# Unread products in four of TensorE's waits: around the gate mix, in the second layer's filling, at the change of token halves

## The chip, the cores and the metric

The kernel runs on all eight NeuronCores of one Trainium2 chip, each with its own row of the batch; the cores exchange nothing. The time is that of the slowest core, in device microseconds. TensorE (PE in the rows) multiplies, VectorE (DVE), ScalarE (ACT) and GpSimd (POOL) do the rest, SyncE (SP) starts most transfers. TensorE's clock has two levels, 2.4 GHz (granted clock 1.00 in the rows) and 1.2 GHz (0.50).

## The reference

Four blocks, each of the form x = x + layernorm(block(layernorm(x))), on 512 tokens by 128 values per core.

- Layer 0 attention: 16 heads of 8 values in a local window of 128, plus a branch over 64 pooled latents; a sigmoid gate mixes the two (`mixed = gate * local + (1 - gate) * remote`), and the output projection follows. This mix is "the mix" below.
- Layer 0 MLP: 128 to 512 to 128, weights rounded to -1, 0, 1.
- Layer 1 attention: 16 heads of 64 values, RMS norm of queries and keys, rotary embedding, causal softmax over blocks of 256 tokens, output projection.
- Layer 1 MLP: 8 experts of width 512, the best two of each token combined.

## The kernel before

Every engine has its own instruction stream, written out by hand in program order; semaphores tie them together (`pe.wait_ge(sem, n)` holds TensorE until the count is reached). Within a stream nothing is reordered, so what stands behind a wait waits too. All times are set by these orders; there is no planner.

`keep_clock_up(n, bk, weights, moving)` (line 798) issues n products of `ident_b` with 512 columns of `masks_b` into the PSUM bank `bk`. Nothing reads them; the bank must be free at that point. The kernel before uses it at the start, ahead of the mix (8 products into bank 6, line 1013), through the layer norms (`keep_clock_through`, line 1024: 8, 4 and 3 products) and inside the first MLP.

Around the mix TensorE turns the last heads, adds the output bias (`bias_rows(1, ...)`), issues the 8 products, waits for VectorE's two gate parts (`mix_ready`), turns the mixed rows (4 transposes, line 1016), waits for ScalarE's copy of them (`mixT_ready`), multiplies by `out_w`, and then goes on to the bias of the MLP and the 15 products of `keep_clock_through(1)`.

The layer 1 attention runs in 8 rounds: four quads of heads for the first token half (256 tokens), then four for the second. `project` makes queries (kind 0), keys (1) and values (2) of a round, VectorE, ScalarE and GpSimd normalise and rotate them, `turn_part` (line 1085) turns them (4 transposes, line 1094, into bank 7), `rows1` (line 1130) makes the scores whose row maxima VectorE takes (`unit_max`), `turn_max1` (line 1154) turns the maxima, `columns` makes the transposed scores, ScalarE exponentiates, VectorE takes the low halves of the weights (`low_weights`, which counts up `lo1`), `values1` multiplies by the values. The stages of several rounds are interleaved in one loop, `for s in range(-FILL, ROUNDS + 2)` (line 1250). The steps before round 0 are the filling: there the first three rounds are projected into banks 6, 0 and 2 and little else is to be done. `rows1(4, ...)` are the first scores of the second half, of which each round has four units instead of two. Bank pairs 0/1 and 2/3 take turns for `columns`; banks 4 and 5 hold the scores of `rows1`.

Of the kernel before, what the change touches and what calls it, by code (L numbers as in the profile page):

```python
# [52 lines left out]
QUADS = PAIRS // 2  # L53
# [9 lines left out]
FIRST1 = tuple(sum(COUNT1[:r]) for r in range(ROUNDS + 1))  # L63
# [21 lines left out]
def build(nc, ins, out):  # L85
    ctx = ExitStack()
    with ctx:  # L87
        def sb(name, shape, dt=F32):
            return ctx.enter_context(nc.sbuf_tensor(name, shape, dt))
# [15 lines left out]
        ident_b = ident_b_t[:, :]  # L105
        masks_b = sb("masks_b", [P, 768], BF16)
# [112 lines left out]
        def bank(i, n=1):  # L219
            return ps[:, i, :] if n == 1 else ps[:, i:i + n, :].rearrange("p b n -> p (b n)")  # L220
# [144 lines left out]
        def _(pool):  # L365
            def split_chunk(k):
                kind, _, hi, lo = staged_chunk(k)
                pool.wait_ge(slot_loaded[k % 2], 16 * (k // 2 + 1))
                pool.wait_ge(high_loaded[kind], 16)
                if k == QKV_CHUNKS + DOWN_CHUNKS:  # L370
                    pool.wait_ge(b_tr, 2 * ROUNDS)
                pool.tensor_tensor(lo, slots[k % 2], hi, ALU.subtract).then_inc(split, 1)
# [421 lines left out]
        def _(pe):  # L794
            def mm(o, l, r, start=True, stop=True):
                return pe.matmul(o, l, r, start=start, stop=stop, skip_group_check=True)  # L796

            def keep_clock_up(n, bk, weights, moving):

                for _ in range(n):  # L800
                    mm(bank(bk)[:, 0:moving.shape[-1]], weights, moving)
# [8 lines left out]
            def bias_rows(bk, w):  # L810

                mm(rows_of(bk), onesf[0:1, :], w[0:1, :].unsqueeze(1).to_broadcast([1, T, D]), stop=False)
# [197 lines left out]

            pe.wait_ge(loaded["gate"], all_of["gate"])
            bias_rows(1, c["out_b"])
            keep_clock_up(8, 6, ident_b, masks_b[:, 0:512])
            pe.wait_ge(mix_ready, len(GATE_PARTS))
            for t in range(T):
                last = pe.transpose(ps[:, 4, t * P:(t + 1) * P], xn[:, t, :], ident_f)
            last.then_inc(mixT_ps, 1)
            pe.wait_ge(mixT_ready, 1)
            for t in range(T):
                last = mm(ps[:, 1, t * P:(t + 1) * P], mixT[:, t * P:(t + 1) * P], c["out_w"][:, :], start=False)  # L1020
# [64 lines left out]
            def turn_part(r, a):  # L1085

                n = 2 * r + a
                pe.wait_ge(b_zn, n + 1)
                if n:
                    pe.wait_ge(b_lo, n)  # L1090
                for x in range(2):
                    for t in range(HT):
                        col = (HT * x + t) * P
                        last = pe.transpose(ps[:, 7, col:col + P], zn[r % 2][a][:, 256 * t + P * x:256 * t + P * x + P],
                                            ident_f)
                last.then_inc(b_tr, 1)

            def lanes(hh):
                return slice(HD1 * hh, HD1 * hh + HD1)
# [30 lines left out]
            def rows1(r, m):  # L1130

                c = r // QUADS
                u, unit = divmod(m, len(ROW_UNITS[c]))
                pair = 2 * (r % QUADS) + u
                if m:
                    pe.wait_ge(mx1_done, FIRST1[r] + m)
                else:
                    pe.wait_ge(b_hi, 2 * r + 2)
                    if r:
                        pe.wait_ge(nm_ready, r)  # L1140
                    if r > 2:
                        pe.wait_ge(ao_done, 2 * (r - 2))
                for n, (qb, col) in enumerate(ROW_UNITS[c][unit]):
                    w = (qb + 1) * P
                    for hh in range(2):
                        mm(ps[:, 4 + hh, col:col + w], qk1[lanes(hh), pair, 0, 0, qb * P:(qb + 1) * P],
                           qk1[lanes(hh), pair, 1, 0, 0:w], start=n == 0, stop=False)
                for qb, col in ROW_UNITS[c][unit]:
                    w = (qb + 1) * P
                    for hh in range(2):  # L1150
                        last = mm(ps[:, 4 + hh, col + w - P:col + w], ident_b, cmask_rows, start=False)
                last.then_inc(sr1, 1)
# [97 lines left out]
            for s in range(-FILL, ROUNDS + 2):  # L1250
# [7 lines left out]
                for r in rows:  # L1258
                    turn_part(r, 1)
# [7 lines left out]
                for r in rows:  # L1267
                    rows1(r, 0)
# [5 lines left out]
                for r in rows:  # L1274
                    rows1(r, 1)
# [4 lines left out]
                for r in rows:  # L1280
                    if COUNT1[r] > 2:
                        rows1(r, 2)
                for r in turn:
                    turn_part(r, 0)
# [754 lines left out]
```

## Time and profile before

| what | value |
|---|---|
| median of 3 runs | 296.21 us (294.9, 296.21, 296.5) |
| the profiled execution: its own time | 297.5 us |
| span of its slowest core (core 4) | 295.7 us |
| spans of its eight cores | 290.0 to 295.7 us |
| PE busy | 254.3 us (86%) |
| DVE busy | 211.4 us (71%) |
| ACT busy | 176.7 us (60%) |
| POOL busy | 160.7 us (54%) |

The page profiles the slowest core; the trace holds the other cores too, which run the same program on other data. A timeline row gives start, duration, engine, line, operation, operands, how many instructions it merges, and in square brackets the idle time ahead of it with the instruction that ended it. A windows row gives, for a stretch from A to B, the busy time and instruction count of each engine, then the granted clock of TensorE, the share of the DMA engines and GB/s. Line 796 is the helper that issues every matmul, so its operands tell which one it is: `ps<-masks_b,ident_b` with 512 columns are unread products.

### The profile page before, as it was taken

Reading aid. Unit: us, or ns where it says so; the run is one execution under the profiler, and the core shown is the slowest. Engines: PE = TensorE matmul, PEld = TensorE weight load, DVE = VectorE, ACT = ScalarE, POOL = GpSimd, SP = SyncE. Lnnn points to the kernel's source line nnn. Section 1 sums busy time; section 2 is a strip of 40 time slices with the busy share of each in tenths; the row PEclk is TensorE's granted clock in tenths of the full one; section 3 lists DMA queues with packets and bytes.
Section 4 is the critical chain, followed back from the end, with each engine's and each line's share of the span. In section 5 each row is a group of like instructions: output and inputs, shape, how many; then the busy total and the mean of one; then the engine's idle time right before and its main releaser. Section 6 shows DMA issues by size and latency. Waiting matters only on the chain. (4 is left out here: it accounts for less than half of the span.)

```text
span 295.7 us, 7166 instructions; the slowest of 8 cores (290.0 to 295.7 us)
## 1 busy us (share of the span) xinstructions
PE 254.3 (86%) x2831; PEld 187.0 (63%) x2831; DVE 211.4 (71%) x494; ACT 176.7 (60%) x334; POOL 160.7 (54%) x147
## 2 busy tenths in 40 slices
PE   7799896999798657989978787989899999999982
PEld 2345564665345334767756565768888787999981
DVE  5456594538467699999996999664966974669553
ACT  2367935444313473899965797656735569666660
POOL 3244478940000096579999467776603564656562
PEclk9799997999779985799986999999999999999998
DMA  6999944036000000000000003656200000000000
GB/s 154 211 157 170 214 153 142 3 49 95 0 2 0 0 1 3 0 2 2 3 0 2 1 2 101 187 152 204 74 2 3 0 3 3 2 0 3 20 1 18
DMA packets 7489, 15.84 MB, mean 54 GB/s; under 512 B 2048, under 2 KB 4256, under 8 KB 7200
## 3 DMA queue, kind: packets, MB, share of 16 engines
q1 hardware_dynamic: 6320, 10.95, 12.8%
q0 software_dynamic: 432, 3.93, 8.5%
q10 hardware_dynamic: 704, 0.50, 0.8%
q8 instruction: 22, 0.36, 0.5%
q14 instruction: 11, 0.09, 0.1%
HBM read 19.05 MB, written 0.26 MB: 65 GB/s over the span
## 5 line engine op out<-in xcount | busy, mean ns | idle before, releaser
L796 PE MATMUL ps<-region 64*128 64x256 bf16 (+7 forms) x524 | 55.2, 267 | 11.4 <-DVE mxw L1656 7.4
L504 POOL TENSOR_TENSOR region<-stage,region 128x512 bf16<-128x512 f32 x32 | 37.2, 1166 | 36.2 <-ACT region L772 36.2
L796 PE MATMUL ps<-masks_b,ident_b 128*128 128x128 bf16 (+2 forms) x258 | 48.6, 299 | 3.1 <-DVE mv L1370 1.9
L796 PE MATMUL ps<-xh,gu_b 128*128 128x256 bf16 x384 | 48.1, 273 | 0.8 <-DVE stage L1865 0.6
L796 PEld LDWEIGHTS ps<-region 64*128 64x128 bf16 (+3 forms) x524 | 30.2, 98 | 25.5 <-DVE mxw L1656 9.3
L1865 DVE TENSOR_TENSOR stage<-region,ps 128x256 f32<-128x256 f32 x64 | 26.2, 417 | 19.6 <-ACT region L778 18.0
L796 PEld LDWEIGHTS ps<-xh,gu_b 128*128 128x128 bf16 x384 | 36.0, 98 | 5.9 <-DVE stage L1865 2.4
L796 PEld LDWEIGHTS ps<-masks_b,ident_b 128*128 128x128 bf16 x258 | 20.8, 103 | 24.8 <-issue 13.9
L778 ACT ACTIVATE region<-ps 128x256 f32<-128x256 f32 x64 | 24.2, 384 | 16.7 <-PE ps L796 16.2
L1656 DVE TENSOR_REDUCE mxw<-ps 128x2 bf16<-128x512 f32 (+3 forms) x32 | 25.6, 823 | 5.3 <-PE ps L796 5.1
L457 POOL TENSOR_TENSOR stage<-gu_b,csq 128x256 f32<-128x256 f32 x16 | 11.6, 724 | 32.8 <-ACT gu_b L650 32.8
L796 PE MATMUL ps<-down_b,region 128*128 128x128 bf16 x384 | 26.5, 219 | 1.6 <-POOL region L504 1.6
L1441 DVE TENSOR_REDUCE mxb<-ps 128x2 bf16<-128x512 f32 (+1 forms) x28 | 18.2, 685 | 12.8 <-PE ps L796 12.5
L796 PE MATMUL ps<-wqkv_b,xh 128*128 128x256 bf16 x144 | 23.5, 311 | 3.0 <-DVE gu_b L1610 1.7
L796 PEld LDWEIGHTS ps<-down_b,region 128*128 128x128 bf16 x384 | 23.8, 98 | 2.9 <-POOL region L504 2.2
L772 ACT CAST region<-stage 128x512 bf16<-128x512 f32 x32 | 19.6, 615 | 5.3 <-DVE stage L1865 5.2
L695 ACT ACTIVATE region<-ps 128x768 bf16<-128x768 f32 (+1 forms) x18 | 15.9, 883 | 10.1 <-PE ps L796 10.0
L478 POOL TENSOR_TENSOR gu_b<-gu_b,rinv 128x512 f32<-128x512 f32 x16 | 16.7, 1041 | 8.7 <-issue 5.8
L696 ACT ACTIVATE ps<-ps 128x768 f32<-128x768 f32 (+1 forms) x24 | 21.3, 886 | 0.0
L1663 DVE TENSOR_TENSOR region<-ps,region 128x768 bf16<-128x768 f32 (+1 forms) x18 | 18.7, 1037 | 3.5 <-ACT ps L696 3.4
L796 PEld LDWEIGHTS ps<-wqkv_b,xh 128*128 128x128 bf16 x144 | 14.6, 110 | 7.9 <-DVE gu_b L1610 2.7
L393 POOL TENSOR_SCALAR region<-region,c_small 128x512 bf16<-128x512 bf16 x6 | 9.3, 1564 | 14.3 <-ACT region L544 14.3
(223 smaller groups left out, 514.3 us busy)
## 6 DMA issues: line engine op xcount, KB each, us to landing
gu_b<-in_gu POOLq DMA_DIRECT2D x1, 2048.0 KB, 24.0
first_w<-in_gu SPq DMA_DIRECT2D x4, 512.0 KB, 3.7
stage<-in_gu SPq DMA_DIRECT2D x4, 512.0 KB, 3.8
stage<-in_wqkv SPq DMA_DIRECT2D x2, 512.0 KB, 14.0
first_w<-in_down SPq DMA_DIRECT2D x2, 512.0 KB, 4.0
stage<-in_down SPq DMA_DIRECT2D x2, 512.0 KB, 3.8
down_b<-in_down POOLq DMA_DIRECT2D x1, 1024.0 KB, 11.1
wqkv_b<-in_wqkv POOLq DMA_DIRECT2D x1, 768.0 KB, 11.0
```

The source lines that it names most:

```text
L457: pool.tensor_tensor(dst[:, :, :, 0:mid], src[:, :, :, mid:HD1], sines(0, mid), ALU.mult)
L478: pool.tensor_tensor(zn[p % 2][a].rearrange("p (k d) -> p k d", d=HD1), rot1[a].rearrange("p (k d) -> p k d", d=HD1), rinv[:, a, :].unsque ...
L504: pool.tensor_tensor(h1[:, m % 4, 1, :], h1f[:, m % 4, :], h1[:, m % 4, 0, :], ALU.subtract)\
L695: act.activation(dst, src, ACT.Exp, scale=SCALE1).then_inc(e1, 1)
L696: act.activation(src, src, ACT.Exp, scale=SCALE1).then_inc(e1, 1)
L772: act.copy(h1[:, n % 4, 0, :], h1f[:, n % 4, :]).then_inc(h1_hi, 1)
L778: act.activation(gact[:, k % RING, :], ps[:, k % RING, 0:256], ACT.Gelu).then_inc(gelu_done, 1)
L796: return pe.matmul(o, l, r, start=start, stop=stop, skip_group_check=True)
L1441: dve.tensor_reduce(mxb[:, g, qb, 2 * half:2 * half + nh], bank(n % 2).rearrange("p (h n) -> p h n", h=nh), X, ALU.max).then_inc(mx0_done, 1)
L1656: last = dve.tensor_reduce(dst[:, :, 0:1], ps[:, 4:6, col:col + (qb + 1) * P], X, ALU.max)
L1663: dve.tensor_tensor(q[:, 1], ps[:, slot1(i):slot1(i) + 2, 0:w], q[:, 0], ALU.subtract).then_inc(lo1, 1)
L1865: dve.tensor_tensor(h1f[:, n % 4, 256 * part:256 * part + 256], gact[:, k % RING, :], ps[:, k % RING, 256:512], ALU.mult).then_inc(h1_read ...
```

## The change

Six calls of `keep_clock_up` are added or made longer, 27 products of 512 columns in all, and one wait is added.

- ahead of the mix: 12 products into bank 6, before it was 8;
- behind the mix's transposes, ahead of the wait for `mixT_ready`: 3 products into bank 6;
- in the filling: 8 products into bank 3 ahead of the first `turn_part`'s wait; in `rows1` of round 0, 2 products ahead of the first unit's wait and 4 ahead of the second's, into bank 3;
- at the change of halves: in `rows1(4, 2)`, a wait for `lo1` to reach `FIRST1[4] - 1` = 7 (the low weights that VectorE reads from banks 0 and 1 are taken), and then 6 products into bank 1, ahead of the wait for the maxima.

```diff
             bias_rows(1, c["out_b"])
-            keep_clock_up(8, 6, ident_b, masks_b[:, 0:512])
+            keep_clock_up(12, 6, ident_b, masks_b[:, 0:512])
             pe.wait_ge(mix_ready, len(GATE_PARTS))
             for t in range(T):
                 last = pe.transpose(ps[:, 4, t * P:(t + 1) * P], xn[:, t, :], ident_f)
             last.then_inc(mixT_ps, 1)
+            keep_clock_up(3, 6, ident_b, masks_b[:, 0:512])
             pe.wait_ge(mixT_ready, 1)
...
             def turn_part(r, a):
                 n = 2 * r + a
+                if n == 0:
+                    keep_clock_up(8, 3, ident_b, masks_b[:, 0:512])
                 pe.wait_ge(b_zn, n + 1)
...
                 pair = 2 * (r % QUADS) + u
+                if r == 0:
+                    keep_clock_up((2, 4)[m], 3, ident_b, masks_b[:, 0:512])
+                if (r, m) == (QUADS, 2):
+                    pe.wait_ge(lo1, FIRST1[r] - 1)
+                    keep_clock_up(6, 1, ident_b, masks_b[:, 0:512])
                 if m:
                     pe.wait_ge(mx1_done, FIRST1[r] + m)
```

## Rows read from the trace of the kernel before

**Rows 1.** Cores: span and mean granted clock.
```profile
core 0: 292.1 us, clock 0.969
core 4: 295.7 us, clock 0.938
```

**Rows 2.** Windows of core 4: PE, PEld, DVE, ACT, POOL busy, then granted clock.
```profile
80.00:85.00 5.00, 5.00 (x12) 1.49 (x11) 4.13 (x23) 0.59 (x2) 0.00 (x0) 0.52 0.00 0
110.00:115.00 5.00, 3.83 (x20) 2.01 (x18) 4.99 (x8) 2.29 (x7) 4.37 (x5) 0.50 0.01 2
155.00:160.00 5.00, 3.94 (x36) 2.90 (x35) 3.30 (x6) 2.13 (x6) 4.54 (x6) 0.51 0.00 0
265.00:270.00 5.00, 5.00 (x60) 4.61 (x59) 4.05 (x13) 3.26 (x8) 2.79 (x3) 1.00 0.02 5
```

**Rows 3.** Timeline of PE on core 4, around the mix.
```profile
72.97 1.90 PE L796 MATMUL ps<-masks_b,ident_b 128*128 128x512 bf16 x8
76.10 0.66 PE L1016 MATMUL ps<-c_ident_f,norm 128*128 128x128 f32 x4 [1.23 <-DVE norm L1557]
77.43 1.57 PE L796 MATMUL ps<-c_out_w,region 128*128 128x128 f32 x8 [0.67 <-ACT region L625]
```

**Rows 4.** The same on core 0: the mix and the products behind it.
```profile
76.13 0.66 PE L1016 MATMUL ps<-c_ident_f,norm 128*128 128x128 f32 x4 [1.23 <-DVE norm L1557]
...
79.60 2.76 PE L796 MATMUL ps<-masks_b,ident_b 128*128 128x512 bf16 x12
```

**Rows 5.** Timeline of PE on core 4: the filling.
```profile
107.70 0.66 PE L1094 MATMUL ps<-c_ident_f,gu_b 128*128 128x128 f32 x4 [2.24 <-POOL gu_b L478]
...
112.68 0.50 PE L796 MATMUL ps<-region 64*128 64x256 bf16 x4 [0.68 <-ACT region L672]
...
116.23 0.50 PE L796 MATMUL ps<-region 64*128 64x256 bf16 x4 [1.22 <-DVE mxw L1656]
...
126.25 0.61 PE L1094 MATMUL ps<-c_ident_f,gu_b 128*128 128x128 f32 x4
```

**Rows 6.** Timeline of PE on core 0: the filling.
```profile
106.15 0.83 PE L1094 MATMUL ps<-c_ident_f,gu_b 128*128 128x128 f32 x4 [2.24 <-POOL gu_b L478]
...
114.93 0.50 PE L796 MATMUL ps<-region 64*128 64x256 bf16 x4 [2.68 <-DVE mxw L1656]
```

**Rows 7.** Timeline of PE on core 6: first and fifth transposes of the filling.
```profile
102.75 0.66 PE L1094 MATMUL ps<-c_ident_f,gu_b 128*128 128x128 f32 x4 [2.24 <-POOL gu_b L478]
...
121.30 0.61 PE L1094 MATMUL ps<-c_ident_f,gu_b 128*128 128x128 f32 x4
```

**Rows 8.** Window of core 6: the second part of the filling.
```profile
114.50:121.30 6.80, 5.32 (x77) 3.94 (x75) 6.10 (x10) 6.50 (x15) 4.86 (x6) 1.00 0.00 0
```

**Rows 9.** Timeline of DVE on core 4: its idle times in the filling.
```profile
117.31 1.03 DVE L1656 TENSOR_REDUCE mxw<-ps 128x2 bf16<-128x512 f32 x2 [0.40 <-PE ps L796]
...
120.55 0.69 DVE L1618 TENSOR_TENSOR gu_b<-ps,csq 128x512 f32<-128x512 f32 x1 [0.43 <-ACT gu_b L650]
...
122.11 1.44 DVE L1625 TENSOR_TENSOR gu_b<-gu_b,stage 128x512 f32<-128x512 f32 x1 [0.28 <-POOL stage L458]
```

**Rows 10.** Timeline of PE on core 4: change of halves.
```profile
152.55 0.39 PE L796 MATMUL ps<-region 64*128 64x512 bf16 x2 [1.77 <-DVE mxw L1656]
...
167.22 0.61 PE L1094 MATMUL ps<-c_ident_f,gu_b 128*128 128x128 f32 x4
```

**Rows 11.** The same on core 0.
```profile
151.24 0.39 PE L796 MATMUL ps<-region 64*128 64x512 bf16 x2 [1.77 <-DVE mxw L1656]
...
154.79 0.40 PE L1158 MATMUL ps<-ident_b,mxw 128*128 128x128 bf16 x4 [1.06 <-DVE mxw L1656]
...
163.64 0.60 PE L1094 MATMUL ps<-c_ident_f,gu_b 128*128 128x128 f32 x4
```

**Rows 12.** Timeline of DVE on core 4: low weights that free bank 1.
```profile
150.08 0.94 DVE L1663 TENSOR_TENSOR region<-ps,region 128x768 bf16<-128x768 f32 x1
```

**Rows 13.** Timeline of PE on core 4: the wait after the first MLP.
```profile
98.74 0.82 PE L796 MATMUL ps<-masks_b,ident_b 128*128 128x512 bf16 x3 [1.90 <-DVE mv L1370]
```

## The prediction

> **What bounds the kernel now.** I read the list of cores first, then TensorE's busy time and granted clock in equal slices, then the timeline of each core where the clock falls. The cores run one program and yet differ: core 0 takes 292.1 us at a mean granted clock of 0.969, core 4, the slowest, 295.7 us at 0.938 [rows 1]. The windows show where: on core 4 the granted clock is 0.52 from 80 to 85 us, 0.50 from 110 to 115 and 0.51 from 155 to 160, the lower level of 1.2 GHz [rows 2]. In each case TensorE had been waiting shortly before: 1.23 and 0.67 us around the mix [rows 3], 2.24 us ahead of the filling's first transposes [rows 5], 1.77 us at the change of halves [rows 10]. These are the waits that the change fills. From about 220 us to the end TensorE is the bound (5.00 of 5.00 us busy at clock 1.00, rows 2) and nothing is changed there, so every microsecond gained ahead of it should reach the end.
>
> What a fall costs can be read without a model, because the fall depends on the core. Core 0 has the same waits as core 4 around the mix and at the change of halves but keeps 2.4 GHz there.
>
> **Behind the mix.** From the mix's transposes to the first transposes of the filling core 4 takes 107.70 - 76.10 = 31.60 us [rows 3, 5], core 0 takes 106.15 - 76.13 = 30.02 us [rows 4, 6]. The fall costs 1.58 us: the 15 products of the layer norm last longer than VectorE's statistics at 1.2 GHz (some 0.42 us each, 12 instructions in 5.00 us, rows 2) and not at 2.4 (12 in 2.76 us, rows 4). Cores 3, 5 and 7 behave as core 4 does, cores 1, 2 and 6 as core 0.
>
> **Change of halves.** From the scores behind the 1.77 us wait to the transposes two rounds on, core 4 takes 167.22 - 152.55 = 14.67 us [rows 10], core 0 takes 163.64 - 151.24 = 12.40 us [rows 11]. The fall costs 2.27 us. Core 2 pays part of it, all others but core 0 the whole.
>
> **The filling.** All eight cores fall here, at different points, and yet take nearly the same. From the first to the fifth transposes core 4 needs 126.25 - 107.70 = 18.55 us [rows 5], core 6 needs 121.30 - 102.75 = 18.55 us [rows 7], although core 6 has its 2.4 GHz back for the last 6.8 us of it [rows 8]. The reason is VectorE, 4.99 of 5.00 us busy [rows 2]. Its idle times in core 4's filling are 0.40 (ended by TensorE), 0.43 (by ScalarE's copy of a projection) and 0.28 us (by GpSimd behind that copy) [rows 9], together 1.11 us, and that is the most that a full clock could give. Below, the cost is that of products which run at 1.2 GHz: 4 of them last 1.7 us in the wait of 1.22 us ahead of the second unit [rows 5], which loses 0.5. Between -1.11 and +0.5 I take -0.3: only the 0.40 hangs directly on TensorE, and core 6 shows that the others hardly move. I also doubt that the clock holds here. At 2.4 GHz TensorE is done sooner and waits longer; core 0, back at 2.4 GHz for a while, waited 2.68 us at the second unit [rows 6], of which four products fill 0.9.
>
> **What the 27 products themselves cost.** At 2.4 GHz one takes 0.22 us (8 in 1.90, 12 in 2.76, rows 3 and 4).
> - Ahead of the mix 4 more are 0.87 us in a wait of 1.23 [rows 3]. Nothing.
> - Behind its transposes 3 are 0.65 us in a wait of 0.67 [rows 3]. Nothing, up to 0.05 late. This is the tightest place; the output projection is queued behind it.
> - Ahead of the first `turn_part` 8 are 1.73 us in 2.24 [rows 5]. Nothing; the next projection is queued behind.
> - In `rows1` of round 0, 2 are 0.43 us in 0.68, 4 are 0.87 in 1.22 [rows 5]. Nothing.
> - At the change of halves the new wait is on the low weights that VectorE takes from 150.08 to 151.02 us [rows 12]. TensorE came to its old wait at 152.55 - 1.77 = 150.78 [rows 10], so it is held 0.25 us more, then issues 6 products in 1.30 us and is through at about 152.35, 0.2 us before the maxima release it. VectorE takes those maxima later in its own order than the low weights, so the new wait can't outlast the old. Behind it stand the third scores, transposes and a projection. Nothing while the clock is full; at 1.2 GHz the 6 last 2.5 us and it is 1.0 us late.
>
> No transfer and no other queue is moved, and the banks written are not in use.
>
> **Does the clock hold?** After the change the waits left are about 0.4 and 0.0 us around the mix, and 0.25, 0.2 and later 1.06 us at the change of halves. Core 0 kept 2.4 GHz through 1.77 and 1.06 us there [rows 11] and through 1.23 us at the mix [rows 4], so far shorter waits should be kept through on nearly all cores. The 1.90 us wait after the first MLP [rows 13] stays unfilled; all eight cores pass it at 2.4 GHz.
>
> **The sum.** Core 4: 295.7 - 1.58 - 2.27 - 0.3 = 291.6 us. Core 0, which had neither fall, gains only the 0.3: 292.1 - 0.3 = 291.8, and becomes the slowest. The others come out lower by the same terms. So the span goes from 295.7 to 291.8, by 3.9 us. The profiled execution took 297.5 us, 1.8 above its span, and is 1.3 above the median of 296.21. I take the 3.9 off the median: 292.3 us. For this kernel a difference under 0.5% (1.5 us) can't be told from none.
>
> The Trainium skill (TensorE: Matmul & The Clock Gate, Part 1) has a rule that speaks against the change: a peak-current limit lowers the clock of a whole die once three of its cores run dense matmuls. By it more products on eight cores would bring a lower clock, not a higher one. The trace disagrees for this kernel: the densest stage, longer than any stretch filled here, has a granted clock of 1.00 [rows 2]. I leave it as one cause of rival C.
>
> **Rivals.**
> - A. The clock holds in one place and not the other. If the waits left at the change of halves (0.25, 0.2 and 1.06 us, with short scores and transposes between them) still bring it down on a slow core, only the mix counts. Core 4 then ends at 295.7 - 1.58 - 0.3 = 293.8 us, minus 1.9: the median goes to 294.3. For it: the 1.06 us wait isn't filled. Against it: core 0 passed it at 2.4 GHz with more idle time ahead.
> - B. No effect: the fall moves to the next open wait, the 1.90 us after the MLP [rows 13] or the rest of 1.06 us, and takes back what was gained, or what is gained is lost where the later parts of the attention wait for weights. About 295.8. For it: the four cores that fell at the mix reach the later waits now at another moment. Against it: cores 0, 1, 2 and 6 did just that and show no other fall.
> - C. Slower: the products run at 1.2 GHz and outlast their waits. It decides from the point where the clock is already down when TensorE comes to them. Ahead of the mix 12 products then last 12 x 0.42 = 5.0 us where there is room for 1.90 + 1.23 = 3.1, which is 1.9 us late; the 3 behind last 1.3 in 0.67, 0.6 late; 296.2 + 2.5 = 298.7 us. Against it: at 72.97 us core 4's products still run at 2.4 GHz (8 in 1.90 us, rows 3).
> - D. The products do less than their count says: the fall comes as before although TensorE is busy. Then the mix's 3 products at 2.4 GHz and the others cost nothing, and the time stays at 296.2; it counts with B.
>
> **Chances.** Forecast 0.68 (290.8 to 293.6), A 0.16 (293.3 to 295.2), B and D 0.12 (294.9 to 296.9), C 0.04. Faster by over 0.5% (under 294.7): the forecast and most of A, 0.82. Within 0.5%: the rest of A and nearly all of B and D, 0.14. Slower: 0.04. The range for 8 in 10: 290.8, where the filling gives its full 1.1, to 294.9, which takes in most of A.
>
> **What would show it.** Right: granted clock 1.00 from 76 to 88 us and from 149 to 162 on all or nearly all cores; 30.0 us from the mix's transposes to the filling's first on every core, and 12.4 us at the change of halves; the slowest core's mean clock up from 0.938 to about 0.97; the filling between 18.0 and 18.6 us whatever its clock. The products should show as 12, 3, 8, 2, 4 and 6 with waits of 0.1 to 0.5 us behind them, and 1.5 or more only at the second unit of the filling. Wrong: a clock of 0.5 at one of the two places (A), at a new one (B), or products of 0.42 us each with no wait behind them (C). If the spans drop by 3.9 us and the time doesn't, what lies around the span has changed.

## The result, and the profile after

The changed kernel takes 293.24 us (median of 9 runs, 292.5 to 294.28), the kernel before 296.29 us beside it (9 runs). The ratio of the two is 0.9918, 95% interval 0.9898 to 0.9938, so the change saves 2.4 us by the ratio (1.8 to 3.0) and 3.05 us by the medians. Executions in which the cores of one die ran several per cent longer at a lower clock (303.86 us here, 303.59 and 303.09 among the 29 of the kernel before in the experiments, 309.36 with the filling alone) are left out of the ratios, the means of the cores and the table. The forecast was 292.3 us, within 290.8 to 294.9: the time lies inside, and it is 0.9 us longer than forecast.

The profiled execution took 294.28 us, 1.9 us more than its span of 292.4. The list of cores, and from the page the first line and the granted clock in 40 slices:

```profile
core 1: 292.1 us, clock 0.973
core 4: 288.7 us, clock 0.984
core 5: 292.4 us, clock 0.973
```

```profile
span 292.4 us, 7220 instructions; the slowest of 8 cores (288.5 to 292.4 us)
...
PEclk9999995999999799899999999999999999999998
```

Core 4, the slowest before at a clock of 0.938 [rows 1], is now 7.0 us shorter and among the first to end; core 5 is last. In its row of slices two dents are left that matter: the seventh slice (about 44 to 51 us, early in the first layer, where nothing was changed) and the fourteenth (95 to 102 us, ahead of the second layer's filling); the seventeenth, 117 to 124 us inside the filling, is a smaller one. The low clock behind the mix and at the change of halves is gone. The windows of core 5 say the same. Columns are those of [rows 2]; the four stretches are the one behind the mix, a new one at about 100 us, the filling, and the change of halves:

```profile
80.00:85.00 5.00, 4.15 (x19) 1.67 (x17) 4.46 (x20) 0.53 (x2) 0.00 (x0) 1.00 0.01 3
98.70:102.00 3.30, 3.30 (x15) 1.92 (x14) 1.15 (x2) 1.39 (x3) 0.07 (x1) 0.53 0.00 0
110.00:115.00 5.00, 2.90 (x23) 1.44 (x21) 5.00 (x8) 2.07 (x5) 4.37 (x6) 1.00 0.02 5
155.00:160.00 5.00, 5.00 (x86) 4.17 (x82) 4.24 (x9) 3.83 (x8) 4.82 (x5) 1.00 0.01 3
```

Three of the four are at 1.00 where [rows 2] had 0.52, 0.50 and 0.51. The second is at 0.53, the lower level, and no such stretch was there before.

TensorE's timeline on core 5 (start, duration, operation, count, in brackets the idle time ahead of it and what ended it):

```profile
72.60 2.76 PE L796 MATMUL ps<-masks_b,ident_b 128*128 128x512 bf16 x12
75.73 0.66 PE L1016 MATMUL ps<-c_ident_f,norm 128*128 128x128 f32 x4 [0.37 <-DVE norm L1565]
76.22 0.81 PE L796 MATMUL ps<-masks_b,ident_b 128*128 128x512 bf16 x3
77.06 1.16 PE L796 MATMUL ps<-c_out_w,region 128*128 128x128 f32 x8
...
96.79 0.82 PE L796 MATMUL ps<-masks_b,ident_b 128*128 128x512 bf16 x3 [1.91 <-DVE mv L1378]
...
99.67 4.32 PE L796 MATMUL ps<-wqkv_b,xh 128*128 128x256 bf16 x24
103.83 1.89 PE L796 MATMUL ps<-masks_b,ident_b 128*128 128x512 bf16 x8
106.62 0.66 PE L1097 MATMUL ps<-c_ident_f,gu_b 128*128 128x128 f32 x4 [0.90 <-POOL gu_b L478]
...
124.56 0.61 PE L1097 MATMUL ps<-c_ident_f,gu_b 128*128 128x128 f32 x4
...
149.39 1.47 PE L796 MATMUL ps<-masks_b,ident_b 128*128 128x512 bf16 x6 [0.30 <-DVE region L1671]
150.86 0.39 PE L796 MATMUL ps<-region 64*128 64x512 bf16 x2
...
163.25 0.60 PE L1097 MATMUL ps<-c_ident_f,gu_b 128*128 128x128 f32 x4
```

and on core 4, for the filling:

```profile
74.81 0.66 PE L1016 MATMUL ps<-c_ident_f,norm 128*128 128x128 f32 x4 [0.37 <-DVE norm L1565]
...
104.85 0.66 PE L1097 MATMUL ps<-c_ident_f,gu_b 128*128 128x128 f32 x4 [0.53 <-POOL gu_b L478]
...
109.37 0.34 PE L796 MATMUL ps<-region 64*128 64x256 bf16 x4 [0.25 <-ACT region L672]
...
113.39 0.34 PE L796 MATMUL ps<-region 64*128 64x256 bf16 x4 [1.82 <-DVE mxw L1664]
...
122.42 0.61 PE L1097 MATMUL ps<-c_ident_f,gu_b 128*128 128x128 f32 x4
```

Read with the intervals of the prediction:
- Mix's transposes to the filling's first: 106.62 - 75.73 = 30.89 us on core 5, 104.85 - 74.81 = 30.04 on core 4. Before there were 31.60 and 30.02 [rows 3 to 6]. Now five cores (0, 1, 3, 5, 7) take 30.8 to 30.9 and three take 30.0; none takes 31.6.
- Filling: 124.56 - 106.62 = 17.94 us on core 5, 122.42 - 104.85 = 17.57 on core 4, against 18.55 [rows 5, 7]. Six cores take 17.6, two (1 and 5) 17.9.
- Change of halves: 163.25 - 150.86 = 12.39 us, against 14.67 on core 4 and 12.40 on core 0 before [rows 10, 11]. Measured from the transposes right behind those scores it is 11.95 us on all eight cores; in the profiled execution of before it was 11.95 on one, 12.90 on one and 14.2 on six. The text below uses this second measure. In the expectations, which count the calls of `turn_part`, it is "turn 11 to turn 13"; the filling is "turn 1 to turn 5", and turn 16 is the last one.
- From the last transposes of the attention's rounds (turn 16) to the first product of the experts: 36.12 us on core 5; core 4 took 35.43 before. Nothing was changed there.

Core 5 against core 4 of before: it reaches the mix 0.37 us earlier, and then come -0.71, -0.61, -2.28 and +0.69, together -3.3 us, which is the difference of the two spans.

Since another core is last in each execution (in the nine timed ones cores 5, 3, 1, 7, 1, 7, 4, 7, 7), the mean of the eight cores' spans is the steadier measure. It is used below beside the medians; "last" is how much the slowest core lies above that mean.

| kernel (runs) | time, median | mean span of the cores | last |
|---|---|---|---|
| before (27) | 296.23 | 292.04 ± 0.11 | 2.4 |
| mix products alone (12) | 295.71 | 291.79 ± 0.19 | 2.0 |
| halves alone (12) | 294.86 | 291.52 ± 0.14 | 1.5 |
| filling alone (11) | 295.02 | 291.42 ± 0.16 | 2.3 |
| the change (9) | 293.24 | 289.65 ± 0.17 | 1.8 |
| the change + MLP wait (6) | 293.12 | 289.45 ± 0.08 | 1.7 |
| ... + second unit (6) | 293.0 | 289.53 ± 0.10 | 1.9 |
| ... + early wait (6) | 291.21 | 288.07 ± 0.07 | 1.3 |
| the change, 16 for 8 (6) | 294.01 | 290.36 ± 0.17 | 1.8 |

(± is the standard error of the mean over the runs; a core execution, below, is one core in one profiled execution; the eight cores of the profiled execution of before have a mean of 293.0.)

### The profile page after: what moved, and what is told of

Same layout as the page of the kernel before. It is cut to its first block and busy times, and to the rows that moved or that the text cites. A ratio compares the mean times of both kernels' runs of the same rounds, so it can differ in the third digit from the quotient of the medians.

```text
span 292.4 us, 7220 instructions; the slowest of 8 cores (288.5 to 292.4 us)
## 1 busy us (share of the span) xinstructions
PE 252.7 (86%) x2858; PEld 185.2 (63%) x2858; DVE 210.9 (72%) x494; ACT 177.0 (61%) x334; POOL 160.8 (55%) x147
## 5 line engine op out<-in xcount | busy, mean ns | idle before, releaser
L796 PE MATMUL ps<-masks_b,ident_b 128*128 128x128 bf16 (+2 forms) x285 | 53.4, 297 | 5.0 <-DVE mv L1378 2.7
L1873 DVE TENSOR_TENSOR stage<-region,ps 128x256 f32<-128x256 f32 x64 | 26.3, 418 | 19.5 <-ACT region L778 17.9
L796 PEld LDWEIGHTS ps<-masks_b,ident_b 128*128 128x128 bf16 x285 | 22.4, 99 | 27.1 <-issue 11.7
L457 POOL TENSOR_TENSOR stage<-gu_b,csq 128x256 f32<-128x256 f32 x16 | 12.2, 760 | 29.4 <-ACT gu_b L650 29.4
L1449 DVE TENSOR_REDUCE mxb<-ps 128x2 bf16<-128x512 f32 (+1 forms) x28 | 18.3, 686 | 13.1 <-PE ps L796 12.8
L796 PE MATMUL ps<-wqkv_b,xh 128*128 128x256 bf16 x144 | 21.9, 298 | 2.2 <-ACT gu_b L650 1.1
L796 PEld LDWEIGHTS ps<-wqkv_b,xh 128*128 128x128 bf16 x144 | 14.2, 107 | 6.7 <-DVE gu_b L1618 2.1
```

The costliest lines, as they stand in the source:

```text
L457: pool.tensor_tensor(dst[:, :, :, 0:mid], src[:, :, :, mid:HD1], sines(0, mid), ALU.mult)
L1449: dve.tensor_reduce(mxb[:, g, qb, 2 * half:2 * half + nh], bank(n % 2).rearrange("p (h n) -> p h n", h=nh), X, ALU.max).then_inc(mx0_done, 1)
L1873: dve.tensor_tensor(h1f[:, n % 4, 256 * part:256 * part + 256], gact[:, k % RING, :], ps[:, k % RING, 256:512], ALU.mult).then_inc(h1_read ...
```

## The experiments

### Each part alone

The first three kernels each hold one part of the change.

Mix: only the 8 made 12 ahead of the mix's transposes and the 3 behind.

```
-            keep_clock_up(8, 6, ident_b, masks_b[:, 0:512])
+            keep_clock_up(12, 6, ident_b, masks_b[:, 0:512])
...
+            keep_clock_up(3, 6, ident_b, masks_b[:, 0:512])
```

> Only the two edits around the mix (12 and 3 products). Theory T (each place is worth what its fall costs, and a fall can move to the next open wait): the clock holds behind the mix on all cores, which gives 1.6 us on those that fell there, but falls after the first MLP's 1.90 us wait on some, which takes 0.85 back; from the mix's transposes to the filling's first 30.0 or 30.9 us on every core. Filling 18.5 us, change of halves 14.2 between the transposes (turn 11 to turn 13) as before. Time 0.7 to 1.6 us under before, ratio 0.995 to 0.998. Rival R (the mix is the main part, the rest follows from it): at least 2.4 us under before, ratio 0.992.

Measured: 295.71 us, ratio 0.9987 (0.9963 to 1.0012): no difference that can be told from none (0.4 us less by the ratio, where 0.7 to 1.6 had been expected; the interval runs from 1.1 less to 0.4 more). Yet the low clock behind the mix is gone on all eight cores: the interval is 30.0 us on four and 30.8 to 30.9 on the other four, never 31.6. Timeline of TensorE on core 0, the wait behind the first MLP:

```profile
95.06 0.82 PE L796 MATMUL ps<-masks_b,ident_b 128*128 128x512 bf16 x3 [1.90 <-DVE mv L1371]
```

The four cores of 30.8 fall behind this wait. The price of a fall there is half of that at the mix, 0.8 for 1.6 us, but it also comes to cores that had paid nothing. At the change of halves, which has no products here, three cores kept their clock and one in part; a window of core 1 there:

```profile
149.00:162.00 13.00, 9.13 (x130) 6.61 (x126) 12.01 (x19) 9.52 (x19) 12.40 (x13) 1.00 0.01 1
```

Halves: only the wait on the low weights and the six products.

```
+                if (r, m) == (QUADS, 2):
+                    pe.wait_ge(lo1, FIRST1[r] - 1)
+                    keep_clock_up(6, 1, ident_b, masks_b[:, 0:512])
```

> Only the added wait and the 6 products at the change of halves. T: turn 11 to turn 13 takes 11.95 us on all cores instead of 14.23 on seven of them; nothing else changes; time 2.0 to 2.3 us under before, ratio 0.992 to 0.993. Rival R: the halves are a small part, ratio 0.997 or more.

Measured: 294.86 us, ratio 0.9950 (0.9927 to 0.9972), 1.5 us less (0.8 to 2.2), under the 2.0 to 2.3 expected, which had seven cores of eight falling here in every execution of the kernel before. The interval is 11.94 us on all eight cores. TensorE on core 0, the transposes right behind the scores and those two rounds on:

```profile
149.65 0.61 PE L1094 MATMUL ps<-c_ident_f,gu_b 128*128 128x128 f32 x4
...
161.59 0.61 PE L1094 MATMUL ps<-c_ident_f,gu_b 128*128 128x128 f32 x4
```

Behind the mix the cores are as before (31.6 on four, 30.0 on four), and none of them falls behind the MLP.

Filling: only the 8 ahead of the first transposes, the 2 and the 4.

```
+                if n == 0:
+                    keep_clock_up(8, 3, ident_b, masks_b[:, 0:512])
...
+                if r == 0:
+                    keep_clock_up((2, 4)[m], 3, ident_b, masks_b[:, 0:512])
```

> Only the 8, 2 and 4 products of the filling. T after seeing the changed kernel: turn 1 to turn 5 takes 17.6 us, or 17.95 where the clock falls at the second unit, instead of 18.4 to 18.8; time 0.6 to 1.0 us under before, ratio 0.997. Rival F (the prediction's bound by VectorE: the filling gains 0.3 alone, and the 1.0 seen in the changed kernel came from what stood ahead of it): 18.3 to 18.5 us on all cores, ratio 0.999.

Measured: 295.02 us, ratio 0.9971 (0.9942 to 1.0001), 0.9 us less by the ratio and at the edge of what can be told. The filling takes 17.55 to 17.58 us on six cores, 17.92 and 18.10 on two: 1.0 us less than 18.55, where the prediction had 0.3. Four cores keep the clock at the change of halves without a product there, one keeps it in part and three lose 2.27 us.

By the ratios the three saved 0.4, 1.5 and 0.9 us, 2.8 together, against 2.4 to 3.05 for the whole. By the mean of the cores they saved 0.25, 0.5 and 0.6, 1.4 together, against 2.4: alone, a part leaves the others' falls in place, and now and then adds one. Whether that makes the difference of 1.0 us is not shown.

### The wait that is left behind the first MLP

The changed kernel with eleven products where four are issued ahead of this wait:

```
-            for n, k in ((norm, 8), (norm + 1, 4)):
+            for n, k in ((norm, 8), (norm + 1, 4 if norm == 1 else 11)):
```

> The changed kernel with 7 more unread products (11 instead of 4) ahead of the second wait of the layer norm after the first MLP, 1.5 us in its wait of 1.90. T: the clock no longer falls there, mix to the filling's first transposes 30.0 us on all eight cores instead of 30.9 on five; time 0.5 to 0.9 us under the changed kernel, about 292.5 us, ratio to before 0.989. Rival M (the fall moves on again to the next open wait, that ahead of the filling or at its second unit): the interval is 30.0 but the filling takes 18.0 us or more on those cores, no gain over the changed kernel, ratio 0.992.

Measured: 293.12 us, ratio 0.9888 (0.9853 to 0.9922). The interval from the mix to the filling is 30.02 us on all eight cores. TensorE on core 6:

```profile
93.14 4.05 PE L796 MATMUL ps<-masks_b,ident_b 128*128 128x512 bf16 x18
97.58 0.82 PE L796 MATMUL ps<-masks_b,ident_b 128*128 128x512 bf16 x3 [0.39 <-DVE mv L1378]
...
106.55 0.66 PE L1097 MATMUL ps<-c_ident_f,gu_b 128*128 128x128 f32 x4 [0.53 <-POOL gu_b L478]
```

The row merges what is issued ahead of the wait, 8 + 11 products where it was 8 + 4 (in some traces, this one too, the record of one is missing); 0.39 us of the 1.90 is left, and the fall is gone. This shows that the 0.85 us of five cores in the changed kernel hang on this wait. In time it is little: the mean of the cores goes from 289.65 to 289.45, where 0.5 to 0.9 us had been expected, and the intervals of the two ratios overlap, so the gain isn't told from none. One reason shows in the profiles: rival M came in part. Behind the 1.82 us wait at the filling's second unit the clock now falls on five cores (0 to 3 and 5), in the changed kernel on two (1 and 5). It costs little there: the filling takes 17.76 to 17.86 us on three of the five and 17.57 on the other two. A window of core 1, one of these two:

```profile
115.50:119.00 3.50, 3.50 (x23) 2.83 (x21) 3.50 (x7) 3.03 (x7) 1.34 (x2) 0.54 0.00 0
```

Next, also 11 in place of 4 ahead of the second unit of the filling, where core 4 still waits 1.82 us:

```
-                    keep_clock_up((2, 4)[m], 3, ident_b, masks_b[:, 0:512])
+                    keep_clock_up((2, 11)[m], 3, ident_b, masks_b[:, 0:512])
```

> The kernel with 11 products in the wait after the first MLP, and 11 instead of 4 at the filling's second unit (2.4 us in a wait that was 1.8 to 2.0 us long behind four products, 2.7 in all). T: the fall left in the filling goes too, turn 1 to turn 5 takes 17.57 us on all eight cores instead of 17.8 on three; no stretch ahead of 220 us is at the lower clock but the one from about 45 to 51 us. Against the kernel with 11 products after the MLP the time falls by 0.1 to 0.3 us, which this measurement can hardly tell. Rival: the 11 products are too long for their wait on some cores, 17.8 us or more on all.

Measured: 293.0 us, ratio 0.9908 (0.9878 to 0.9938). 30.02, 17.57 and 11.95 us on every core, and a mean of 289.53, the same as without it. The falls at the second unit are gone, and as they had cost at most 0.3 us on three cores, the time doesn't show it.

Then, also ten ahead of the first layer's wait that a ScalarE result ends, where core 5 of the changed kernel waited 3.85 us:

```
             if h in TURN0_AT:
+                if g == 0:
+                    keep_clock_up(10, 1, ident_b, masks_b[:, 0:512])
                 pe.wait_ge(oT_ready, g + 1)
```

> As the one before, and 10 unread products into bank 1 ahead of the wait for layer 0's first turned values (at 43 to 46 us, 2.2 us in a wait that lasted 1.4 to 4.5, mostly 2.7). T: the fall at 45 to 52 us goes on most cores. Cores that kept their clock there took 27.1 us from this wait's end to the mix (core 6 of the changed kernel and cores 1 and 6 of before), the others 28.6 to 29.6; so 1.5 to 2.4 us less on those, and about 1.5 us less in the time: 291.0 to 291.8 us, ratio to before 0.983 to 0.986. Rival: the wait is too long for the products on the slowest cores (over 3.8 us on core 5), the fall stays there and the time stays with it, 0.988 to 0.990.

Measured: 291.21 us (290.93 to 291.54), ratio 0.9838 (0.9814 to 0.9862): 4.8 us less than before. Its slowest run is below the fastest of the changed kernel (292.5). Its cores:

```profile
core 2: 287.9 us, clock 0.998
core 3: 289.5 us, clock 0.990
```

TensorE on core 0, where the clock holds:

```profile
43.75 2.10 PE L796 MATMUL ps<-masks_b,ident_b 128*128 128x512 bf16 x9 [0.16 <-issue]
45.90 0.66 PE L948 MATMUL ps<-c_ident_f,region 128*128 128x128 f32 x4
...
72.95 0.66 PE L1018 MATMUL ps<-c_ident_f,norm 128*128 128x128 f32 x4 [0.37 <-DVE norm L1567]
```

and on core 3, the one core that still fell here, with its window right behind:

```profile
46.98 0.65 PE L948 MATMUL ps<-c_ident_f,region 128*128 128x128 f32 x4 [1.90 <-ACT region L580]
...
75.64 0.66 PE L1018 MATMUL ps<-c_ident_f,norm 128*128 128x128 f32 x4 [0.37 <-DVE norm L1567]
```

```profile
48.30:51.70 3.40, 3.40 (x38) 2.12 (x35) 1.38 (x2) 0.92 (x1) 3.40 (x3) 0.50 0.26 101
```

From the early transposes to the mix it is 72.95 - 45.90 = 27.05 us with the clock and 75.64 - 46.98 = 28.66 without: 1.6 us, as at the mix. In the changed kernel the cores come to the mix between 73.3 and 75.7 us.

### Taking single edits out, and adding to one

Out of the changed kernel were taken, one at a time: the 3 behind the mix's transposes; the 4 added ahead of the mix; the 8 ahead of the filling; the 2 and 4 in it. One execution each, so their times (294.35, 294.47, 297.1 and 295.5 us, the kernel before at 297.4 beside them) say little; the intervals are what they are for. Without the 3:

```
-            keep_clock_up(3, 6, ident_b, masks_b[:, 0:512])
```

> The changed kernel without the 3 products behind the mix's transposes (12 ahead stay). Read over the eight cores of one profile, from the mix's transposes to the filling's first: 31.6 us where the clock falls behind the mix. T1 (the 12 ahead are enough: 0.4 + 0.7 us of waiting left): no core at 31.6. T2 (the wait right at the transposes matters too): one to three cores at 31.6.

With 8 as before in place of 12:

```
-            keep_clock_up(12, 6, ident_b, masks_b[:, 0:512])
+            keep_clock_up(8, 6, ident_b, masks_b[:, 0:512])
```

> The changed kernel with 8 products ahead of the mix as before and the 3 behind its transposes. Waits left 1.24 and 0.0 us. T1 (the 12 do the work): two to four of eight cores at 31.6 us from the mix's transposes to the filling's first. T2 (either edit alone brings the waiting under what the clock bears): none at 31.6.

Measured without the 3: 30.0 us on two cores, 30.8 to 30.9 on six, none at 31.6. Without the 4 more: 30.0 on five, 30.8 on three, none at 31.6. So in these executions either of the two edits at the mix was enough to keep its clock; in the three kernels with neither (before, halves alone, filling alone) it fell on four, four and two cores of eight.

Without the 8:

```
-                if n == 0:
-                    keep_clock_up(8, 3, ident_b, masks_b[:, 0:512])
```

> The changed kernel without the 8 products ahead of the filling's first transposes; the 2 and 4 in the first scores' waits stay. T: the 2.24 us wait brings the clock down on at least six of eight cores, turn 1 to turn 5 takes 18.0 to 18.6 us there, against 17.57 with the 8, and the time goes up by 0.4 to 0.9 us. Rival: the 2 and 4 do it, 17.57 us on most cores.

Without the 2 and the 4:

```
-                if r == 0:
-                    keep_clock_up((2, 4)[m], 3, ident_b, masks_b[:, 0:512])
```

> The changed kernel without the 2 and 4 products in the waits of the filling's first scores; the 8 ahead of the first transposes stay. Waits of 1.24, 0.68 and 2.7 us follow one another at the full clock. T: the clock falls later than in the kernel before, at the first scores, on at least six of eight cores; turn 1 to turn 5 takes 17.8 to 18.3 us there. Rival: 17.57 us on most cores, and only the 8 matter.

Measured: without the 8 the filling still takes 17.6 us on five cores, 17.8 on one and 18.1 on two. My theory had at least six cores fall without them; the rival, that the later products do most, was right. Without the 2 and 4 it takes 18.55 us on seven cores and 17.94 on one, where the theory had 17.8 to 18.3, so they carry nearly the whole gain. TensorE on core 4 of the last one:

```profile
105.39 0.66 PE L1097 MATMUL ps<-c_ident_f,gu_b 128*128 128x128 f32 x4 [0.52 <-POOL gu_b L478]
...
113.92 0.50 PE L796 MATMUL ps<-region 64*128 64x256 bf16 x4 [2.68 <-DVE mxw L1662]
...
123.94 0.61 PE L1097 MATMUL ps<-c_ident_f,gu_b 128*128 128x128 f32 x4
```

The scores of the second unit last 0.50 us as in [rows 5], not 0.34, behind a wait of 2.68: the same row as core 0 had before [rows 6].

The kernel without the 8 took 297.1 us because of its core 4, which fell once more where none of the others did, in the projections behind the attention:

```profile
215.00:219.00 4.00, 4.00 (x66) 3.94 (x62) 0.86 (x4) 0.58 (x1) 0.00 (x0) 0.57 0.02 4
```

It took 38.22 us from the last rounds to the experts, and its span was 295.2 us, 4.2 over the mean of its cores. Whether the missing 8 have a part in a fall 110 us later stays open.

With 16 products in place of the 8:

```
-                    keep_clock_up(8, 3, ident_b, masks_b[:, 0:512])
+                    keep_clock_up(16, 3, ident_b, masks_b[:, 0:512])
```

> The changed kernel with 16 instead of 8 products ahead of the filling's first transposes. It measures the room that the prediction read from the row (2.24 us). T: 16 products last 3.45 us at the full clock, 1.2 us more than the wait, so the stretch from the mix to the filling's first transposes grows from 30.0 (30.9 where the clock falls after the MLP) to 31.2 (32.1), and the time by 1.2 us to about 294.4. Rival C of the prediction in general form (an unread product costs its 0.22 us wherever it stands): 8 more cost 1.7 us; rival Z (nothing, as VectorE and GpSimd set the pace in the filling anyway): 0.

Measured: 294.01 us, ratio 0.9936 (0.9902 to 0.9971). TensorE on core 4:

```profile
76.05 0.66 PE L1016 MATMUL ps<-c_ident_f,norm 128*128 128x128 f32 x4 [0.36 <-DVE norm L1565]
...
103.65 3.62 PE L796 MATMUL ps<-masks_b,ident_b 128*128 128x512 bf16 x16
107.11 0.60 PE L1097 MATMUL ps<-c_ident_f,gu_b 128*128 128x128 f32 x4
...
123.89 0.61 PE L1097 MATMUL ps<-c_ident_f,gu_b 128*128 128x128 f32 x4
```

16 outlast the wait: no idle time is left, and the filling begins 107.11 - 76.05 = 31.06 us behind the mix, 1.04 later than 30.02. But from there it takes 16.78 us, 0.8 less than 17.57, on all cores (the likely reason, not tested, is that VectorE, which bounds this stage, got on with its own queue meanwhile). So by the two intervals too many products in a filled wait cost 0.25 us here, not 1.0 and not the 1.2 expected. The spans say more: their mean is 0.7 us above that of the changed kernel (290.36 ± 0.17 against 289.65 ± 0.17). The other intervals of the profiled execution don't show where that comes from, and it stays open; the products gain nothing in any case.

### The stretch ahead of the experts

Nothing was changed there, and it has a part in which core is last: 34.6 to 36.1 us. On core 5 of the changed kernel VectorE and then GpSimd:

```profile
205.12 1.71 DVE L1710 TENSOR_TENSOR means<-mv,rstd 128x2 f32<-128x2 f32 x1
...
208.66 1.95 DVE L1395 TENSOR_SCALAR norm<-x,mv,rstd 128x128 f32<-128x128 f32 x2
```

```profile
204.69 2.12 POOL L372 TENSOR_TENSOR gu_b<-first_w,gu_b 128x1024 bf16<-128x1024 f32 x1 [1.05 <-DMA first_w<-in_gu]
208.14 2.13 POOL L372 TENSOR_TENSOR gu_b<-stage,gu_b 128x1024 bf16<-128x1024 f32 x1 [1.33 <-DMA stage<-in_gu]
```

An operation on 2 columns lasts 1.71 us and ends at 206.83; GpSimd's subtraction ends at 206.81. To test it, that subtraction, which makes the low parts of the weights, was cut to 8 of 1024 columns for the last five chunks (five experts). TensorE then takes the high part in the low part's place, so its products are as many as before; the kernel leaves the low parts of these weights out.

```
+            n = 8 if k >= CHUNKS - 5 else 1024
+            pool.tensor_tensor(lo[:, 0:n], slots[k % 2][:, 0:n], hi[:, 0:n], ALU.subtract)
...
+                    last = mm(o, gu_b[:, 1 if e < 3 else 0, e, w], xh[:, 0, q], start=False)
```

> The changed kernel, where GpSimd makes only 8 of 1024 columns of the low parts of the last five experts' first weights, and TensorE uses the high part in their place; the number of TensorE's products is the same. It is for one stretch: from the attention's last query and key transposes (turn 16) to the first product of the expert MLP, which took 34.6 to 36.1 us in the changed kernel and 34.6 to 35.8 before. T: it varies because VectorE's small operations on SBUF (means, normalised rows) last 0.4 to 2.4 us while a 2.13 us subtraction of GpSimd runs; with those gone it is 34.6 us on all eight cores. Rival: the spread has another cause and stays.

Measured: 292.64 us in one execution, and 34.57 to 34.58 us on all eight cores. The same operations on core 5, and GpSimd's on core 0:

```profile
204.97 0.15 DVE L1711 TENSOR_TENSOR means<-mv,rstd 128x2 f32<-128x2 f32 x1
...
207.75 0.59 DVE L1396 TENSOR_SCALAR norm<-x,mv,rstd 128x128 f32<-128x128 f32 x2
```

```profile
203.55 0.20 POOL L373 TENSOR_TENSOR gu_b<-first_w,gu_b 128x8 bf16<-128x8 f32 x1 [2.34 <-DMA first_w<-in_gu]
```

0.15 for 1.71 us and 0.59 for 1.95. The spread of the cores in this stretch is the chance of meeting GpSimd's subtraction, whose start hangs on a transfer, and not the clock.

## Why the prediction was right, and where it wasn't

**The two falls themselves.** Right. The clock is 1.00 behind the mix and at the change of halves on all eight cores. In the twelve kernels with products at one place or the other the result has no exception: 88 of 88 core executions with the six products take 11.95 us, and in none with mix products does the clock fall behind the mix. What a fall costs, read by setting a core that falls beside one that doesn't, held too: 2.27 us at the halves (14.22 against 11.95), and at the mix 1.58 for those cores that keep the clock to the end of the interval.

**The products cost nothing.** Right. Behind the 12, 3, 8, 2 and 4 there are still 0.37, 0.03, 0.53 to 0.90, 0.25 and 1.82 us of waiting. The six at the halves should have been through 0.2 us before the maxima. They start after a wait of 0.30 us, their row lasts 1.47, and it ends as the scores begin; 0.30 + 1.47 is the 1.77 us of waiting there was before [rows 10], so nothing was lost. The margin is there too, though no idle time is shown for it: 12 products last 2.76 us and 8 last 1.89, 0.22 for each more, so six are issued in 1.30 us, and the next instruction could have begun about 0.17 us earlier than it did. A seventh would by this estimate have been some 0.05 us late.

**"The 1.90 us wait after the first MLP stays unfilled; all eight cores pass it at 2.4 GHz."** This step failed, and with it "30.0 us on every core". It was read from cores of which four had fallen at the mix and the other four happened to pass. With the mix filled, five of eight fall behind this wait and lose 0.85 us each. That is rival B in part, at the very place it named, with a price of 0.85 where B had everything taken back. The kernel with the mix products alone shows the move (four cores), eleven products in the wait take it away (0 of 24 core executions in the three kernels that have them). What I had argued against B, that cores 0, 1, 2 and 6 show no other fall, held for this wait alone (all four fell in the filling, and 1, 2 and 6 at the change of halves), and it rested on four cores of one execution.

**The filling, -0.3 us.** The term was mis-sized: it is -1.0 (18.55 to 17.57), near the end of the range that I had set aside. The step that failed is "core 6 shows that the others hardly move": core 6 had its clock back for the second part only [rows 8], and the gain isn't in that part alone. VectorE's idle times on core 4 of the changed kernel, beside [rows 9]:

```profile
114.09 1.03 DVE L1664 TENSOR_REDUCE mxw<-ps 128x2 bf16<-128x512 f32 x2 [0.17 <-PE ps L796]
...
118.27 1.45 DVE L1633 TENSOR_TENSOR gu_b<-gu_b,stage 128x512 f32<-128x512 f32 x1 [0.18 <-POOL stage L458]
```

0.40 became 0.17, 0.28 became 0.18, and the 0.43 behind ScalarE's copy is no longer there: 0.76 of the 1.0 us. The last one is the one I had called not directly TensorE's; the likely reason, not tested alone, is that the copy waits for a projection, and that ran at 1.2 GHz. Counted from start to start, the whole 1.0 us lies at these places: behind the filling's first transposes the first of the three operations starts 9.61 us before and 9.24 now, the last 14.41 and 13.42. A little of it is not in the waits listed, so their 1.11 us was not a strict bound. The doubt that the clock would hold here was wrong as well: it held through the filling on the six cores of 17.57. A wait of 1.82 us is left at the second unit, as forecast ("1.5 or more"); behind it the clock falls on the other two cores, whose filling takes 17.94.

**"Core 0 becomes the slowest": the sum.** 291.8 for the span and -3.9; measured 292.4 and -3.3 in the profiled executions, and -3.05 by the medians. The sum took one core of one execution from start to end. But which core is last is drawn anew each time, also by two things that the change doesn't touch: the early fall at 44 to 52 us, worth 1.5 to 2.2 in this execution (28.52 to 29.25 us to the mix against 27.05), and the meeting with GpSimd ahead of the experts, up to 1.5. And the profiled execution of before was a heavy one: the mean of its cores is 293.0, of 27 others 292.04. Seven of its eight cores lost time at the change of halves; in the kernels with the mix or the filling alone, where that place is as before, it is five and four. So part of what I took off had not been in the median. That the number came within 0.9 us is thus in part luck, as four errors offset each other: the filling gave 0.7 more than said, the MLP's wait took back 0.5 on the mean (five cores of eight by 0.85), the stretch ahead of the experts was longer by 0.4 on the mean of the cores in this execution, and the falls removed were fewer in a typical execution than in the profiled one.

**The rivals.** A (the halves don't hold) is refuted by every kernel that has the six products. C (the products at 1.2 GHz) didn't come up: 12, 8 and 6 of them took 2.76, 1.89 and 1.47 us on the slowest core, where 12 at the lower clock would have taken 5.0. D (they don't count) is refuted by each part alone, where the clock holds at the filled place. With the long waits up to the experts filled on all eight cores, core 2 shows a clock of 0.998 over its whole span, and in all fourteen profiled executions no core but one (the one above at 215 us) is below 1.00 between 165 and 280 us, where all eight multiply most densely. The rule of the Trainium skill that was weighed in the prediction (TensorE: Matmul & The Clock Gate, Part 1), a lower clock for a die whose cores run dense matmuls, is thus not borne out by these executions either.

**Open.** Why the fall behind the MLP comes on none of 16 core executions without the mix products and without the filling's (before, halves alone), on 2 of 8 with the filling alone, and on 34 of 64 with mix products and this wait unfilled. The length of the wait is 1.9 us in all of them. In the same way 7 of 16 cores kept the clock through the wait at the halves with mix or filling alone (two more lost it for a part only), and one of 8 in the profiled execution of before. Whether a wait of this length brings the clock down is a matter of chance in these runs, and the moment at which it comes may have a part; no run here settles what decides it. Nor was the gain of the MLP products alone told apart from none, nor is it clear what the 16 products cost beyond their intervals.

## What to carry to other kernels

When the clock falls in some cores and not in others of the same execution, the cores are each other's experiment: subtract the intervals, and the price of a fall stands there without a model. But a stretch that passed at full clock is no proof that it always will: once the falls ahead of it are gone, every other open wait of nearly two microseconds must be counted with a chance, so fill them together: here the early one (1.7 to 3.9 us), left alone by the change, took another 1.5 us off the mean of the cores once it was filled. A wait is worth filling by what its fall costs, not by its length: at the filling's second unit, with 1.8 us of waiting, it was 0 to 0.4 us in the changed kernel and the one with the MLP's wait filled. To size a small gain on eight cores, average their spans over several executions and don't follow the one that was slowest in the profile.

## What the runs showed of the hardware beside this

VectorE's small operations can wait inside themselves for GpSimd. 2 columns took 1.71 us and ended within 0.02 us of GpSimd's 2.12 us subtraction, and took 0.15 us when that was short. The Trainium skill (SBUF — State Buffer, Who interferes with whom) says that a VectorE instruction with two SBUF inputs contends with a GpSimd instruction that reads SBUF, and calls the shared port pair an exclusive lock. The trace agrees: VectorE's operation starts second, at 205.12 against 204.69 us, and the two end together, at 206.83 and 206.81.

Sixteen products that made TensorE 1.04 us late at the filling's start left it 0.25 late at the end: 0.8 us came back inside a stage in which VectorE is busy throughout (5.00 of 5.00 us). Here a late start ahead of a stage that another engine bounds was not paid in full.
